# First attention layer: the softmax factors turned once per half turn, spread by DMA, and applied on GpSimd

### What is the reference?

```python
B, S, D, N_HEADS, HEAD_DIM = 2, 1024, 128, 16, 64
q, k, v = (proj(w) for w in (wq, wk, wv))            # (B, heads, S, 64)
scores = einsum('bhqd,bhkd->bhqk', q, k) * HEAD_DIM ** -0.5
scores = where(causal, scores, -inf)
probs = softmax(scores, axis=-1)
out = einsum('bhqk,bhkd->bhqd', probs, v)
out = out.transpose(0, 2, 1, 3).reshape(B, S, 1024)
return einsum('bse,he->bsh', out, wo)
```

### Which lines change?

Only the first attention changes. The row sums of a half's 16 items go to one tile `den0`, and VectorE inverts all 16 columns at once. TensorE transposes the 128 x 16 reciprocals once for each half, during the next half's first group, into `pO[0:16, P:2P]`; VectorE copies them out, SyncE stores them to HBM (8 KB) and reads them back with each head's row spread to 64 partitions (2 x 256 KB). VectorE copies the values raw from `pO` to `attnT`. GpSimd multiplies the half's 128 x 1024 values in place by the spread factors. For the last half this comes after the last group, and the output projection of batch 1 waits for it; that of batch 0 waits for the product before.

```diff
@@ SyncE
+            def spread(half):
+                sp.wait_ge(turned_copied, half + 1)
+                sp.dma_start(factors[half, :, :].rearrange("h (t q) -> (h t) q", q=P), factorsT[:, :]).then_inc(factors_out, 16)
+                if half == 0:
+                    sp.wait_ge(q_p, 5 * (FC1 + 1))
+                else:
+                    sp.wait_ge(rescaled, half)
+                sp.wait_ge(factors_out, 16 * (half + 1))
+                for h in range(HPC):
+                    sp.dma_start(rsb0[h * DH0:(h + 1) * DH0, :], factors[half, h:h + 1, :].to_broadcast([DH0, S]))\
+                        .then_inc(factors_in, 16)
             halves(0, 0)
             for c in range(CH0):
                 halves(c, 1)
+                if c > 0:
+                    spread(2 * c - 1)
                 if c + 1 < CH0:
                     sp.wait_ge(A[0]["t"], plan.projection(c, 1, 2, 1) + 1)
                     sp.dma_start(w0s[:, :, :], w0[c + 1, :, :, :]).then_inc(ld_w0, 16)
+                spread(2 * c)
+                if c + 1 < CH0:
                     halves(c + 1, 0)
+            spread(B * CH0 - 1)
@@ GpSimd
+            for half in range(CH0 * B):
+                values = attnT[:, half % B, half // B, :]
+                pool.wait_ge(A[0]["n"], (half + 1) * ST)
+                pool.wait_ge(factors_in, 16 * HPC * (half + 1))
+                pool.tensor_tensor(values, values, rsb0, ALU.mult).then_inc(rescaled, 1)
             powers(1)
@@ ScalarE
-                    if plan.ends_group(i - QUEUED):
+                    if k == 1 and plan.ends_group(i - QUEUED):
                         factors_out(a, plan.group(i - QUEUED))
...
+                        half, at_half = divmod(i, plan.per // B)
+                        if k == 0:
+                            total = den0[:, half % 2, h, qt:qt + 1]
+                            if half >= 2 and at_half == 0:
+                                act.wait_ge(dens_inverted, half - 1)
...
-                                             accum_out=den[:, g % 4, h:h + 1]).then_inc(a["p"], 1)
+                                             accum_out=total).then_inc(a["p"], 1)
@@ VectorE
+            def copy_turned(half):
+                dve.wait_ge(turned, half + 1)
+                if half >= 1:
+                    dve.wait_ge(factors_out, 16 * half)
+                nc.vector.tensor_copy(factorsT[:, :], pO[0:HPC * ST, P:2 * P]).then_inc(turned_copied, 1)
                 def outputs(g):
-                    dve.wait_ge(a["rs"], g + 1)
-                    nc.vector.tensor_tensor(put(*plan.order[g]), pO[:, 0:P], rs[:, g % 2, :], ALU.mult).then_inc(a["n"], 1)
+                    if k == 0:
+                        dve.wait_ge(a["o"], g + 1)
+                        if g % ST == 0 and g > 0:
+                            copy_turned(g // ST - 1)
+                        nc.vector.tensor_copy(put(*plan.order[g]), pO[:, 0:P]).then_inc(a["n"], 1)
+                    else:
...
+                def invert(half):
+                    dve.wait_ge(a["p"], (half + 1) * (plan.per // B))
+                    if half >= 1:
+                        dve.wait_ge(turned, half)
+                    nc.vector.reciprocal(rden0[:, :, :], den0[:, half % 2, :, :]).then_inc(dens_inverted, 1)
...
-                    summed = plan.ends_group(i - 2)
+                    summed = k == 1 and plan.ends_group(i - 2)
...
+                    if k == 0 and i >= 2 and (i - 1) % (plan.per // B) == 0:
+                        invert(i // (plan.per // B) - 1)
@@ TensorE
+            def turn(half):
+                pe.wait_ge(dens_inverted, half + 1)
+                if half >= 1:
+                    pe.wait_ge(turned_copied, half)
+                nc.tensor.transpose(pO[0:HPC * ST, P:2 * P], rden0[:, :, :].rearrange("p h t -> p (h t)"), ident)\
+                    .then_inc(turned, 1)
             def values(k, g, i):
...
-                pe.wait_ge(a["rd"], g + 1)
-                nc.tensor.transpose(pO[:, P:2 * P], rdb[:, g % 2, :], ident)
+                if k == 0 and g % ST == 0 and g > 0:
+                    turn(g // ST - 1)
+                if k == 1:
+                    pe.wait_ge(a["rd"], g + 1)
+                    nc.tensor.transpose(pO[:, P:2 * P], rdb[:, g % 2, :], ident)
...
             pe.wait_ge(A[0]["n"], len(L[0].order))
+            turn(CH0 * B - 1)
+            pe.wait_ge(rescaled, CH0 * B - 1)
             pe.wait_ge(ld_w, 16 * 13)
             for n in range(NT):
+                if n == ST:
+                    pe.wait_ge(rescaled, CH0 * B)
```

More of the change, by code:

```diff
@@ L228, in build @@
         ident = cst[:, C_IDENT:C_IDENT + P]
+        den0 = sb("den0", [P, 2, HPC, ST])
+        rden0 = sb("rden0", [P, HPC, ST])
+        factorsT = sb("factorsT", [HPC * ST, P])
         den = sb("den", [P, 4, HPG])
@@ L262, in build @@
         w2e = wq_t[:, 1, :].rearrange("p (c d) -> p c d", c=FC1)
+        rsb0 = wq_t[:, :, :].rearrange("p t f -> p (t f)")
         split = nc.dram_tensor("split", (2, PARTS, D, T), BF16, kind="Internal").ap()
+        factors = nc.dram_tensor("factors", (CH0 * B, HPC, S), F32, kind="Internal").ap()
         pS = [ctx.enter_context(nc.psum_tensor(f"pS{i}", [P, 2 * BANK], F32)) for i in range(2)]
@@ L292, in build @@
         y_done = [sem(f"y_done{k}") for k in range(5)]
+        dens_inverted, turned, turned_copied, factors_out, factors_in, rescaled = (sem(n) for n in ("dens_inverted", "turned", "turned_copied", "factors_out", "factors_in", "rescaled"))
         names = ["s", "mx", "z", "p", "t", "cp_act", "cp_dve", "rd1", "rd", "o", "rs", "n"]
@@ L515, in attention @@
                             act.wait_ge(a["t"], plan.round_of[i - NPROB] + 1)
-                        if g >= 4 and h == 0:
-                            act.wait_ge(a["rd1"], g - 3)
+                        half, at_half = divmod(i, plan.per // B)
[4 more added lines that the diff above has]
+                        else:
+                            total = den[:, g % 4, h:h + 1]
+                            if g >= 4 and h == 0:
+                                act.wait_ge(a["rd1"], g - 3)
                         act.wait_ge(a["mx"], i + 1)
@@ L680, in outputs @@
                 def outputs(g):
-                    dve.wait_ge(a["rs"], g + 1)
-                    nc.vector.tensor_tensor(put(*plan.order[g]), pO[:, 0:P], rs[:, g % 2, :], ALU.mult).then_inc(a["n"], 1)
+                    if k == 0:
[3 more added lines that the diff above has]
+                        nc.vector.tensor_copy(put(*plan.order[g]), pO[:, 0:P]).then_inc(a["n"], 1)
+                    else:
+                        dve.wait_ge(a["rs"], g + 1)
+                        nc.vector.tensor_tensor(put(*plan.order[g]), pO[:, 0:P], rs[:, g % 2, :], ALU.mult).then_inc(a["n"], 1)
+                def invert(half):
[3 more added lines that the diff above has]
+                    nc.vector.reciprocal(rden0[:, :, :], den0[:, half % 2, :, :]).then_inc(dens_inverted, 1)
                 def reciprocals(g):
@@ L775, in _ @@
             attention(0, lambda c, b, qt: attnT[:, b, c, qt * P:(qt + 1) * P])
+            copy_turned(CH0 * B - 1)
             def y_ready(k):
```

### What does the profiler show before the change?

How to read it: one execution, slowest core, us unless ns; L and a number is a source line. 1 busy time by engine, 2 the same in 40 slices (tenths; PEclk the granted TensorE clock), 3 DMA queues, 4 the chain that set the end, 5 groups by cost and what they waited for, 6 DMA issues and landing times.

```text
span 1369.9 us, 29417 instructions
## 1 busy us (share of the span) xinstructions
PE 1171.7 (86%) x10570; PEld 863.5 (63%) x10570; DVE 958.6 (70%) x2577; ACT 885.8 (65%) x2124; POOL 84.9 (6%) x89
## 2 busy tenths in 40 slices
PE   3698998989899998989999995448888888888886
PEld 2476776757676676768876764225655655656674
DVE  4566666657566666756453428759989999999964
ACT  2476676757666666766224340558988998998933
POOL 1600000000000000000120003200000000000033
PEclk9899999999999999999989997769989999999999
DMA  4302112120112112020000000251121121020001
GB/s 118 82 17 53 38 48 53 47 53 17 47 38 51 50 48 53 18 69 9 2 31 12 17 18 1 68 94 17 21 36 18 20 36 29 9 36 1 2 2 31
DMA packets 26605, 48.30 MB, mean 35 GB/s; under 512 B 3770, under 2 KB 13650, under 8 KB 26338
## 3 DMA queue, kind: packets, MB, share of 16 engines
q1 hardware_dynamic: 25666, 44.90, 14.6%
q10 hardware_dynamic: 800, 1.57, 0.4%
HBM read 17.10 MB, written 4.19 MB: 16 GB/s over the span
## 4 chain that ended last, share of the span: by engine, by line
PE 55%; DVE 19%; issue 14%; ACT 8%; DMA 2%; POOL 1%; SPq 1%; ACTq 0%; DVEq 0%; POOLq 0%
PE pO L939 12%; PE pT L998 11%; PE pS L974 9%; DVE Zb L705 9%; PE pT L911 4%; PE pS L1056 4%; ACT probs L520 3%; PE pT L1068 3%; DVE Sm L719 3%; PE pS L1017 2%; PE pT L915 2%; PE pO L928 2%; PE pS L978 1%; PE pS L1153 1%; PE pS L1133 1%
## 5 line engine op out<-in xcount | busy, mean ns | idle before, releaser
L998 PE MATMUL pT<-cst,probs 128*128 128x128 f32 x2304 | 369.2, 287 | 54.9 <-ACT probs L520 53.3
L998 PEld LDWEIGHTS pT<-cst,probs 128*128 128x128 f32 x2304 | 250.2, 143 | 141.6 <-ACT probs L520 96.9
L509 ACT COPY PT<-pT 128x512 f32<-128x512 f32 (+3 forms) x597 | 276.0, 485 | 38.1 <-PE pT L998 34.7
L520 ACT ACTIVATE probs<-pS,nmax 128x128 f32<-128x128 f32 (+7 forms) x256 | 190.6, 744 | 81.7 <-DVE nmax L715 74.4
L939 PE MATMUL pO<-PT,V 128*64 128x128 f32 (+1 forms) x4608 | 229.9, 277 | 0.0
L715 DVE TENSOR_REDUCE nmax<-pS 128x1 f32<-128x128 f32 (+7 forms) x256 | 192.5, 752 | 45.0 <-PE pS L978 41.7
L520 ACT ACTIVATE probs<-Sm,nmax 128x128 f32<-128x128 f32 (+7 forms) x256 | 199.3, 778 | 29.0 <-DVE nmax L719 23.0
L705 DVE TENSOR_SCALAR Zb<-pS 128x128 bf16<-128x128 f32 (+7 forms) x256 | 192.7, 753 | 21.0 <-PE pS L978 20.7
L974 PE MATMUL pS<-Kh,Qs 128*128 128x512 f32 (+2 forms) x384 | 168.7, 443 | 43.7 <-ACT probs L520 36.7
L719 DVE CUSTOM_DVE_ANT_0 Sm<-pS,Zb 128x128 f32<-128x128 f32 (+7 forms) x256 | 193.4, 755 | 4.5
L939 PEld LDWEIGHTS pO<-PT,V 128*64 128x64 f32 (+1 forms) x4608 | 179.7, 113 | 23.6 <-ACT PT L509 0.7
(11 more groups left out here) (172 smaller groups left out, 1339.7 us busy)
## 6 DMA issues: line engine op xcount, KB each, us to landing
Qs<-Ql SPq DMA_DIRECT2D x32, 256.0 KB, 3.4
Kh<-Kh SPq DMA_DIRECT2D x32, 256.0 KB, 3.7
Kl<-Kl SPq DMA_DIRECT2D x32, 256.0 KB, 4.6
QS<-split SPq DMA_DIRECT2D x72, 64.0 KB
KS<-split SPq DMA_DIRECT2D x72, 64.0 KB
w0s<-in_w SPq DMA_DIRECT2D x8, 192.0 KB, 2.4
split<-parts SPq DMA_DIRECT2D x2, 768.0 KB, 3.5
split<-parts ACTq DMA_DIRECT2D x2, 768.0 KB, 12.0
```

Source lines behind the costliest of these rows:

```text
L509: nc.scalar.copy(PT[:, g % 2, h, k0 * P:(k0 + nk) * P], pT[r % TBANKS][:, 0:nk * P])\
L520: nc.scalar.activation(probs[:, i % NPROB, 0:n], src[:, 0:n], ACT.Exp, bias=nmax[:, i % 4:i % 4 + 1], scale=sign, accum_out=den[:, g % 4, ...
L998: m = nc.tensor.transpose(pT[r % TBANKS][:, kt * P:(kt + 1) * P], probs[:, item % NPROB, (k0 + kt) * P:(k0 + kt + 1) * P], ident)
```

### How long did it take before?

| | |
|---|---|
| median of 3 runs (lowest to highest) | 1375.11 us (1374.87 to 1376.83) |
| the profiled execution, its span | 1371.67 us, 1369.9 us |
| TensorE matmuls, busy share of the span | 86% |
| VectorE, ScalarE, GpSimd | 70%, 65%, 6% |
| mean granted TensorE clock | 0.957 |
| TensorE waiting for ScalarE's exponentials, 110 to 690 us | 32.5 us in 42 waits |
| DMA copies of 256 KB between partitions, issue to landing | 3.4 us (Qs), 3.7 us (Kh), 4.6 us (Kl) |

### What did the forecast say?

TensorE was taken to set the first attention's pace; 1375.1 - 13.4 (transposes) - 4 (value-block wait) - 6 (exponential waits) + 4 (tail) = 1355.7 us, predicted as 1356, range 1344 to 1368, faster 0.88, same 0.06, slower 0.06.

### Faster or slower?

The edit saved 1.5% of the run time.

| | before | after |
|---|---|---|
| median, first comparison | 1375.97 us | 1356.30 us |
| ratio | | 0.9854, 95% interval 0.9826 to 0.9882 |
| median, second comparison | 1376.70 us | 1355.00 us |
| ratio | | 0.9840, 95% interval 0.9816 to 0.9864 |
| profiled execution, span | 1369.9 us | 1355.8 us |

The change makes the kernel 20 to 22 us faster.

What follows compares the result with a forecast made beforehand.

Steps and rivals of the forecast that it cites:

- Transposes: First attention, TensorE: 128 turns of reciprocals become 16, so 112 x 0.12 = 13.4 us leave the path.
- A value block no longer waits behind ScalarE: First attention: value blocks' wait for VectorE behind ScalarE, 5.3 us in the stretch, gives back about 4 us.
- Shorter waits for the exponentials: First attention: TensorE's 32.5 us of waits for exponentials shrink by 6 us with a freer ScalarE and VectorE.
- The tail: Attention's end: last spread and product take 9 us, batch 0's projection covers 7.4, GpSimd's powers queue behind; 4 us charged.
- The rival: SyncE's in-order queue: late spreads start each of 15 Q and K halves 2 us late; 1382 us, slower 0.06.

### Why was the prediction right, though half of its terms were not?

The forecast was 1356 us, and the kernel takes 1356.3 (1355.0 in a second comparison). The main cause is the one that the forecast put first: TensorE sets the pace of the first attention, and 112 of its 128 transposes of reciprocals are gone. Putting 112 such transposes back into the new kernel, and nothing else, made it 1375.9 us, as slow as the old one; leaving them out of the old kernel, and nothing else, made it 1363.75 us, 12 us faster. The other 8 us go with the freed ScalarE and VectorE, whose work, put back alone, made the new kernel 1365.4 us; they came only once the transposes were gone. That the sum came out within 1 us is luck: the other terms missed by several us each, the sum had none for the clock, and the misses cancelled.

- **Transposes, forecast 13.4 us: right.** It was 112 times 0.12 us, the step on the chain of waits. Leaving the transposes out of the old kernel shortened a pair of halves (two heads, both batches, clock at 2.4 GHz) from 77.83 to 76.28 us, and putting them into the new one lengthened it from 75.87 to 77.64: 12.4 and 14.2 us for the eight pairs. The listed 293 ns of one such transpose would have given 33 us. The Trainium skill, "Perfetto Trace Analysis", section "Tensor Engine Instruction (MATMUL, LD_WEIGHTS)", says that the end of a matmul in a profile is estimated and not observed; the steps of 0.12 us, under half of the listed length, are in line with that, though overlap alone would give them too.
- **A value block no longer waits behind ScalarE, forecast 4 us: nothing.** This step failed. It took a wait of the value block for VectorE's multiplication as a wait for ScalarE's copy ahead of it. The old kernel with VectorE copying the raw values at once, and all else kept, took 1377.5 us (ratio 0.9999, interval 0.9979 to 1.0019), with the same 16 waits of together 5.3 us. They end with VectorE's place in its own queue: in 14 of the 16 it first had to make the low parts of Q rows for a later half, and ScalarE had finished 2.7 to 3.5 us before VectorE began the multiplication. In the new kernel these waits are 7.8 us, some of them behind the copy of the turned factors that the change added to VectorE's queue.
- **Shorter waits for the exponentials, forecast 6 us: the saving is there, the shorter waits are not.** TensorE's waits for the exponentials were to shrink with a freer ScalarE and VectorE; they stayed at 32.5 us before and 33.3 after. Yet with ScalarE's copy and VectorE's reciprocal and widening put back into the new kernel, a pair of halves took 76.49 us in place of 75.87, 5.0 us for eight, and the kernel 1365.4 us, 9 to 10 us more. Next to the transposes the same work is worth 77.83 - 77.64 us a pair, or 1.5 us, and nothing in the timed runs. VectorE's part costs 0.41 us in each half of batch 1, ScalarE's 0.24 us in each half of batch 0. Which idle time of TensorE it is that shrinks stays open.
- **The tail, forecast 4 us lost: nothing.** The term was mis-sized at its first step: the output projection of batch 0 was taken as 64 rows of the trace, 7.4 us, but each fp32 product has two rows there. The 256 rows take 28.8 us, so batch 0 takes 14.4, and the last product is done 8.85 us after the projection begins. The forecast of 9 us for transpose, copy, store, spread and product was right. GpSimd's powers do stand behind the product, with 0.24 us to spare, and from the projection's start to the last normalised tiles it is 36.98 us before and 36.95 after; with the product 4.8 us later it was 3.6 us more.
- **The rival, each half 2 us late because the copies of Q and K come behind a late spread in SyncE's queue:** it did not happen. The attention's 35.4 us halves come at the same length throughout, and no wait for these copies appears after the start. Its price was also mis-added: 1382 us is 1375.1 - 23.4 + 30 without the tail; with the tail of 4 us it is 1386.
- **Not in the sum: the clock.** The attention is 17.2 us shorter in the profiles, the kernel 20 to 22 us in the timed runs. Over 49 runs of the old kernel the mean granted clock was 0.954 (median), over 10 of the new one 0.9605: about 126 and 107 us of the span at 1.2 GHz, from 2 x (1 - clock) x span. A line through the 49 runs gives 0.28 us of time for each us at 1.2 GHz, so these 19 us are worth an estimated 5 us. The falls in the attention come once a turn at most, among the shortest groups; TensorE had been busy for 4.24 of the 6.5 us ahead of one. The Trainium skill, "TensorE: Matmul & The Clock Gate", section "What's actually happening", has the lower clock as the default state, which activity lifts; that agrees with the place of these falls. The part that goes with the clock is ScalarE's copy: profiles of five kernels with it stood at 1.2 GHz for 15.9 to 25.2 us of the attention, profiles of those without it, in the same order of groups, for 13.9 or less. With the copy alone put back the new kernel took 1363.8 us, 8 us more, of which the halves at full clock show 1.5. How the copy brings the clock down stays open.

### What carries over to other kernels?

Price what leaves the pacing engine by its step on the chain of waits, and count rows of the trace against the program before multiplying: here an fp32 product is two rows, a transpose one. A wait that names an engine can be that engine's place in its own queue; taking out the other link of the chain then brings nothing, as with the 16 waits here. What relief of the other engines is worth can depend on the pacing one: here it paid only once the transposes were gone. When work moves to a slow engine at the end of a stage, compare its end with the next stage's first use on that engine, too, as the margin here was 0.24 us.

### What did the runs show that was not expected?

GpSimd's products of 2.37 us (128 x 1024) beside VectorE cost nothing: with the products cut to 4 of 1024 columns a pair of halves (two heads, both batches) took 75.84 us, with them 75.87, and VectorE's busy time in a half was 23.74 us in both. The Trainium skill, "SBUF — State Buffer", section "Who interferes with whom", says that VectorE does not contend with GpSimd where it reads at most one SBUF operand outside its two-port modes; VectorE's maxima and copies in this stretch read PSUM, and the measurement agrees.

The order of the groups in batch 0 is worth 8 us, about as much as ScalarE's and VectorE's relief together (9 to 10 us in the timed runs): with the query tiles of batch 0 in the order 7 0 6 1 5 2 4 3 the new kernel took 1346.7 us against 1355.0 beside it, while changing the order of both batches another way made it 1370.9 us.
